# Last stage of a four-layer graph and expert network: where the router's logits and ranks stand, and when each step comes

## What was changed

It touches nothing before the last stage, apart from naming the bank of the rank products in the calls. In the last stage:

- The router's logits go to bank 6 or 7, behind the 128 columns of the down product, one slot after their transposes (`LG_AT`). ScalarE copies them into `LG` (`r_store`, new in its program) when the down product of this bank is done; VectorE's copy is gone. The router's transposes wait for `rd.xt` in place of `rd.st` or `rd.ranks_sb`.
- The rank products go to bank 0, the bank of the input transposes; they wait for both input copies of the group, and the next input transposes wait for the ranks' copy.
- The tables are new: LSTM results in slots 1 to 7, router transposes in slots 10 to 13 and 16 to 19, five of the eight normalisations on VectorE, and GpSimd's steps one to four slots earlier. The second routing begins in slot 32 in place of 30.
- The routing's fifteen steps become fourteen: the second expert is chosen in step 2, two parts of the weights share step 4, and step 3 is empty.

```diff
--- before.py
+++ after.py
@@ -327,12 +328,14 @@
         t_tr, t_x, t_ln, t_rstd = (sem("t_" + n) for n in "transposed added stats rstd".split())
         r_cols = [[b[:, u * BANK:(u + 1) * BANK] for u in range(2)]
                   for b in (xt[1], xn[1][:, :, :].rearrange("p t d -> p (t d)"))]
-        T_AT = {1: 1, 2: 2, 4: 3, 6: 4, 7: 5, 8: 6, 10: 7}
-        XN_ACT_AT = {9: 0, 11: 2, 17: 4, 19: 5, 21: 6, 23: 7}
-        XN_DVE_AT = {9: 1, 11: 3}
-        R_AT = {12: 0, 13: 1, 14: 2, 15: 3, 22: 4, 24: 5, 25: 6, 26: 7}
-        ROUTE_AT = {1: 16, 2: 30}
-        HOME_FIRST, LN_AT, IN_AT, HOME_MORE, HOME_REST = 24, (2, 7), (28, 52), 29, 72
+        T_AT = {1: 1, 2: 2, 3: 3, 4: 4, 5: 5, 6: 6, 7: 7}
+        XN_ACT_AT = {7: 0, 9: 2, 15: 7}
+        XN_DVE_AT = {8: 1, 10: 3, 12: 4, 13: 5, 14: 6}
+        R_AT = {10: 0, 11: 1, 12: 2, 13: 3, 16: 4, 17: 5, 18: 6, 19: 7}
+        LG_AT = {i + 1: g for i, g in R_AT.items()}
+        ROUTE_AT = {1: 16, 2: 32}
+        RANK_STEP, RANK_COPY_STEP = 4, 5
+        HOME_FIRST, LN_AT, IN_AT, HOME_MORE, HOME_REST = 24, (2, 6), (27, 48), 29, 68
 
 
         ND2 = NS // 8
@@ -971,6 +973,12 @@
                     ins = act.activation(XR[:, t, 0:D], X[:, q, :], ACT.Identity, scale=RSTD[:, q:q + 1],
                                          bias=NMR[:, q:q + 1])
                 ins.then_inc(rd.xn, 1)
+
+            def r_store(i):
+                g = LG_AT[i]
+                act.wait_ge(d2_y, i - 1)
+                act.activation(LG[:, NH + 4 * g:NH + 4 * g + 4, :],
+                               bank[6 + i % 2][:, P:P + 4 * E].rearrange("p (j e) -> p j e", e=E), ACT.Copy).then_inc(rd.st, 1)
 
             def d2_act(i):
                 g, j = i // 8, i % 8
@@ -984,6 +992,8 @@
                     d2_rows(g, 1)
                 if j == 6 and g + 1 < ND2:
                     d2_rows(g + 1, 0)
+                if i in LG_AT:
+                    r_store(i)
                 if 2 <= i < ROWS_ON_ACT + 2:
                     rows_out(i - 2)
                 if i in XN_ACT_AT:
@@ -991,8 +1001,8 @@
                 for b, at in ROUTE_AT.items():
                     if i == at + 2:
                         route_exp(1, rd, b)
-                    if i == at + 5:
-                        route_copies(1, rd, b)
+                    if i == at + RANK_COPY_STEP:
+                        route_copies(1, rd, b, bank[0])
 
             d2_rows(0, 0)
             d2_rows(0, 1)
@@ -1098,13 +1108,13 @@
                     pe.matmul(bank[2 + c][:, :], w1_sb[:, c * P:(c + 1) * P], xt[u][:, 0:BANK],
                               start=True, stop=True).then_inc(r.h, 1)
 
-            def rank(layer, r, b, target=1):
+            def rank(layer, r, b, target):
 
                 m = flat(space[layer, b].mask)
                 n = m.shape[1]
                 pe.wait_ge(r.mask, b + 1)
-                pe.matmul(bank[target][:, 0:n], before[:, :], m, start=True, stop=True)
-                pe.matmul(bank[target][:, n:2 * n], ones[:, :], m, start=True, stop=True).then_inc(r.ranks, 1)
+                pe.matmul(target[:, 0:n], before[:, :], m, start=True, stop=True)
+                pe.matmul(target[:, n:2 * n], ones[:, :], m, start=True, stop=True).then_inc(r.ranks, 1)
 
             def b1_transposes(b):
                 pe.wait_ge(rb.xn, b // 2 + 1)
@@ -1397,25 +1407,26 @@
                     r = R_AT[i]
                     if r == 0:
                         pe.wait_ge(t_x, 2 * NGH)
-                    elif r == NGH // 2:
-                        pe.wait_ge(rd.ranks_sb, 2)
                     else:
-                        pe.wait_ge(rd.st, NGH + r)
+                        pe.wait_ge(rd.xt, NGH + r)
                     r_transposes(1, r, bank[1])
                 d2_up(i, j, g % 2, g, i < 2)
                 if j == 2 and g > 0:
                     d2_transposes(g, 1)
-                if j == 6 and g + 1 < ND2:
-                    d2_transposes(g + 1, 0)
                 if i in T_AT:
                     pe.wait_ge(t_x, NGH + T_AT[i])
                     t_transposes(1, T_AT[i], bank[1])
-                if i in R_AT:
-                    r_logits(1, R_AT[i], bank[1], 0)
                 for b, at in ROUTE_AT.items():
-                    if i == at + 4:
-                        pe.wait_ge(rd.st, NGH + b * (NGH // 2))
-                        rank(1, rd, b)
+                    if i == at + RANK_STEP:
+                        pe.wait_ge(d2_xt, 2 * g + 2)
+                        rank(1, rd, b, bank[0])
+                    if i == at + RANK_STEP + 2:
+                        pe.wait_ge(rd.ranks_sb, b + 1)
+                if j == 6 and g + 1 < ND2:
+                    d2_transposes(g + 1, 0)
+                if i in LG_AT:
+                    pe.wait_ge(d2_yo, i - 3)
+                    r_logits(1, LG_AT[i], bank[6 + j % 2], P)
                 if i >= 2:
                     d2_down(i - 2, j, er[0], i < 4)
@@ -2087,19 +2098,21 @@
                     p.second()
                 elif step == 2:
                     p.keys(1)
-                elif step == 3:
                     p.chosen(1)
-                elif step in (4, 5, 6):
-                    p.weights(step - 4)
-                elif step in (7, 8, 9):
-                    p.counts(step - 7)
-                elif step == 10:
+                elif step == 4:
+                    p.weights(0)
+                    p.weights(1)
+                elif step == 5:
+                    p.weights(2)
+                elif step in (6, 7, 8):
+                    p.counts(step - 6)
+                elif step == 9:
                     p.places()
-                elif step in (11, 12):
-                    p.rows(step - 11)
-                elif step == 13:
+                elif step in (10, 11):
+                    p.rows(step - 10)
+                elif step == 12:
                     p.table()
-                elif step == 14 and p.b == 1:
+                elif step == 13 and p.b == 1:
                     p.carries()
 
             for part in range(3):
@@ -2117,8 +2130,6 @@
                                       ALU.mult).then_inc(d2_m, 1)
                     if i in T_AT:
                         t_add(1, T_AT[i], bank[1])
-                    if i in R_AT:
-                        r_store(1, R_AT[i], 1, bank[1])
                     if i == ROWS_ON_ACT + 2:
                         dve.wait_ge(d2_yo, ROWS_ON_ACT)
                     if i >= ROWS_ON_ACT + 2:
@@ -2130,7 +2141,7 @@
                     if i in XN_DVE_AT:
                         r_norm(1, XN_DVE_AT[i], rd_xn_dve)
                     for b, at in ROUTE_AT.items():
-                        if at <= i < at + 15:
+                        if at <= i < at + 14:
                             d2_route(in_d[b], i - at)
                     if 4 <= j < 7 and g + 1 < ND2:
                         d2_slots(g + 1, j - 4)
```

More of the change, by code:

```diff
@@ L255, in build @@
         NG = NTILE // 4
+        NGH = NG // HALVES
         Ht = [view(R2, u * KH * BANK, KH, BANK) for u in range(2)]
@@ L445, in known_below @@
             return isinstance(g, int) and g < n
-        NGH = NG // HALVES
         NXH = NX // HALVES
@@ L830, in b1_part_copy, with route_copies @@
                 act.activation(part_sb[b % 2], bank[6][:, :], ACT.Copy).then_inc(b1_part_sb, 1)
-            def route_copies(layer, r, b, source=1):
+            def route_copies(layer, r, b, source):
                 w = space[layer, b]
@@ L835, in route_copies @@
                 act.wait_ge(r.ranks, b + 1)
-                act.activation(flat(w.rank), bank[source][:, 0:n], ACT.Copy)
-                act.activation(flat(w.tot), bank[source][:, n:2 * n], ACT.Copy).then_inc(r.ranks_sb, 1)
+                act.activation(flat(w.rank), source[:, 0:n], ACT.Copy)
+                act.activation(flat(w.tot), source[:, n:2 * n], ACT.Copy).then_inc(r.ranks_sb, 1)
             def route_exp(layer, r, half):
@@ L868, in _ @@
                     if c == 2 and p in CHOICE_TURNS:
-                        route_copies(0, rb, CHOICE_TURNS[p])
+                        route_copies(0, rb, CHOICE_TURNS[p], bank[1])
                     if c >= 2 and p + 1 < NA:
@@ L887, in body @@
                     if first:
-                        route_copies(0, rb, 2, 7)
+                        route_copies(0, rb, 2, bank[7])
                         route_exp(0, rb, 2)
@@ L949, in _ @@
                     if half > 0 and n == 8:
-                        route_copies(1, rd, 0)
+                        route_copies(1, rd, 0, bank[1])
                 act.wait_ge(l_h, (half + 1) * NL)
@@ L1187, in _ @@
                 if p in CHOICE_TURNS:
-                    rank(0, rb, CHOICE_TURNS[p])
+                    rank(0, rb, CHOICE_TURNS[p], bank[1])
                 if p + 1 < NA:
@@ L1211, in b2_pe @@
                 if first:
-                    rank(0, rb, 2, 7)
+                    rank(0, rb, 2, bank[7])
                 elif known_below(g, 2):
@@ L1340, in _ @@
```

(2 more changed lines are left out.)

## The program it belongs to

```python
def _L1_ffn_ref(x, router_w, w1, w2, w3):
    logits = flat @ router_w.T
    probs = jax.nn.softmax(logits, axis=-1)
    topk_probs, topk_idx = jax.lax.top_k(probs, TOP_K)
    topk_probs = topk_probs / (jnp.sum(topk_probs, axis=-1, keepdims=True) + 1e-09)
    onehot = jax.nn.one_hot(topk_idx, N_EXPERTS, dtype=flat.dtype)
    gates = jnp.einsum('nk,nke->ne', topk_probs, onehot)
    h1 = jnp.einsum('nc,ehc->neh', flat, w1)
    h3 = jnp.einsum('nc,ehc->neh', flat, w3)
    h = jax.nn.silu(h1) * h3
    y = jnp.einsum('neh,ech->nec', h, w2)
    out = jnp.einsum('ne,nec->nc', gates, y)
    return out.reshape(B, T, C)
```

## Where the time went without the edit

| | us |
|---|---|
| median of 3 runs | 1126.43 |
| lowest, highest run | 1121.11, 1127.13 |
| span of the profiled execution | 1120.3 |
| the profiled execution's own time | not listed apart from the three runs |
| TensorE (PE) busy | 1007.3 (90%) |
| VectorE (DVE) busy | 602.7 (54%) |
| ScalarE (ACT) busy | 543.0 (48%) |
| GpSimd (POOL) busy | 507.0 (45%) |
| mean granted TensorE clock | 0.965 of full speed |

### Profiler output for the unedited kernel

The page is one execution under the profiler, slowest core; times in us unless marked ns, Lnnn a source line. Parts: engine busy times, 40 slices in busy tenths (PEclk is TensorE's granted clock), DMA queues, the critical chain, the costliest instruction groups (busy, mean ns, idle before and its releaser), DMA issues.

```text
span 1120.3 us, 17902 instructions
## 1 busy us (share of the span) xinstructions
PE 1007.3 (90%) x5432; PEld 711.0 (63%) x5433; DVE 602.7 (54%) x1834; ACT 543.0 (48%) x1016; POOL 507.0 (45%) x939
## 2 busy tenths in 40 slices
PE   4788978899998899999999899998979999999981
PEld 2333423577776644664586346546878999999981
DVE  6965697501156355564765675435435754444464
ACT  4567855434443386665335756644454532332320
POOL 5751366760562620000131027771622767777763
PEclk9799999899999999999999999999989999999996
DMA  9850001242343100000000002116444777786878
GB/s 278 345 230 1 1 20 60 68 127 71 92 111 85 39 19 3 1 0 1 1 1 1 1 23 83 49 47 183 151 142 136 227 239 241 241 274 229 315 282 264
DMA packets 98151, 131.15 MB, mean 117 GB/s; under 512 B 12130, under 2 KB 67986, under 8 KB 97170
## 3 DMA queue, kind: packets, MB, share of 16 engines
q1 hardware_dynamic: 85522, 104.11, 29.1%
q0 software_dynamic: 12544, 25.98, 7.0%
HBM read 85.47 MB, written 44.58 MB: 116 GB/s over the span
## 4 chain that ended last, share of the span: by engine, by line
PE 71%; DVE 17%; ACT 5%; issue 3%; POOL 2%; DMA 1%; DVEq 0%; POOLq 0%; SPq 0%; ACTq 0%
PE bank L1373 15%; PE bank L1347 14%; PE bank L1354 9%; PE bank L1383 7%; PE bank L1223 5%; PE bank L1098 5%; PE bank L1263 2%; PE bank L1291 2%; PE bank L1363 1%; PE bank L1280 1%; DVE sb_R L1469 1%; PE bank L1064 1%; PE bank L1252 1%; DVE sb_R L1499 1%; DVE sb_R L1507 1%
## 5 line engine op out<-in xcount | busy, mean ns | idle before, releaser
L1347 PE MATMUL bank<-sb_R,sb_wih_sb 128*128 128x512 f32 (+2 forms) x504 | 200.1, 547 | 5.3 <-ACT sb_XS L837 3.8
L943 ACT ACTIVATE sb_R<-bank,sb_lb_sb 128x512 f32<-128x512 f32 (+2 forms) x252 | 152.2, 634 | 73.3 <-PE bank L1354 67.1
L706 POOL DMA_INDIRECT expert_out<-sb_R,sb_slot_row x136 | 134.4, 988 | 98.7 <-ACT sb_R L962 52.8
L2116 DVE TENSOR_TENSOR sb_R<-sb_R,bank 114x384 f32<-114x384 f32 x136 | 75.3, 554 | 162.1 <-PE bank L1383 152.7
L1347 PEld LDWEIGHTS bank<-sb_R,sb_wih_sb 128*128 128x128 f32 x504 | 95.7, 191 | 102.2 <-issue 80.3
L982 ACT ACTIVATE sb_R<-bank 114x384 f32<-114x384 f32 x136 | 66.7, 490 | 176.7 <-PE bank L1373 176.6
L1383 PE MATMUL bank<-sb_BIG,sb_R 114*128 x816 | 115.0, 277 | 0.3 <-DVE sb_R L2051 0.2
L1354 PE MATMUL bank<-sb_R,sb_whh_sb 128*128 128x512 f32 (+2 forms) x288 | 111.2, 529 | 1.0 <-DVE sb_R L2011 1.0
L613 POOL TENSOR_TENSOR sb_ln_p<-sb_ST 128x8 f32<-128x8 f32 (+2 forms) x14 | 3.3, 236 | 227.4 <-DVE sb_ST L1584 158.5
L1383 PEld LDWEIGHTS bank<-sb_BIG,sb_R 114*128 114x128 f32 x816 | 102.7, 193 | 0.6 <-issue 0.6
L1373 PE MATMUL bank<-sb_xt,sb_BIG 128*114 128x128 f32 x816 | 101.6, 275 | 0.0
(11 more groups left out here) (297 smaller groups left out, 1711.4 us busy)
## 6 DMA issues: line engine op xcount, KB each, us to landing
sb_BIG<-up_t SPq DMA_DIRECT2D x68, 342.0 KB, 5.5
sb_wih_sb<-up_t SPq DMA_DIRECT2D x34, 342.0 KB, 4.9
sb_whh_sb<-up_t SPq DMA_DIRECT2D x34, 342.0 KB, 3.8
sb_XS<-expert_in SPq DMA_DIRECT2D x17, 528.0 KB
expert_in<-sb_R SPq DMA_DIRECT2D x17, 512.0 KB, 6.1
sb_R<-expert_out SPq DMA_DIRECT2D x7, 1024.0 KB, 9.5
sorted_in<-sb_R SPq DMA_DIRECT2D x9, 512.0 KB, 5.4
sb_XS<-sorted_in SPq DMA_DIRECT2D x18, 256.0 KB, 3.2
```

Of the source, the lines that this page charges most:

```text
L706: pool.indirect_dma_start(out=expert_out, out_offset=bass.IndirectOffsetOnAxis(ap=slot_row[:, i:i + 1], axis=0), in_=yd[i // 8 % RING][:, ...
L943: act.activation(gb[s][k][:, 0:c], bank[4 * s + k][:, 0:c], funcs[k], bias=lb_sb[:, (p - 1) * GATES + k:(p - 1) * GATES + k + 1]).then_inc ...
L1347: mm = pe.matmul(bank[4 * s + k][:, 0:c].rearrange("p (w b) -> p w b", b=GH), wih_sb[:, p - 1, k * P:(k + 1) * P], xin, start=True, stop=( ...
L2116: dve.tensor_tensor(hm[j % 2][0:HC, :], sl[j % 2][0:HC, :], bank[3 + 2 * (j % 2)][0:HC, 0:KU * P], ALU.mult).then_inc(d2_m, 1)
```

## On the chip

Run time went down by 1.6%.

The changed kernel takes 1107.57 us (median of 4 runs, 1100.82 to 1109.24); the kernel before, beside it on the same chip, 1124.41 us (1121.11 to 1127.13). The ratio is 0.984, interval 0.981 to 0.987: 1.6% shorter, clear of the scatter of the runs. Run again beside the last three experiments it took 1103.94 us against 1124.91, ratio 0.982 (0.978 to 0.986).

The account below looks back on a forecast made before the run. TensorE was taken to bound the last stage. Gains of 17.8 us less 0.8, 0.1 and 0.2 give 16.7, plus 3.3 at the end: 20.0 off 1126.43, so 1106.4 us; range 1098.5 to 1114.5.

Parts of the forecast that it names:

- The waits of the transposes, logits and ranks: Last stage, up to slot 47: TensorE's router waits for copies and mask go, 4.1 + 1.4 + 4.0 + 2.3 us.
- The low clock: Last stage, up to slot 47: rows slowed by the lower clock and restarts behind stops go, 6.0 us gained.
- Transposes in a row: Input transposes in two slots running wait for VectorE's add: 0.27 us each, three more pairs, 0.8 us lost.
- The exponential: Second routing: ScalarE's exponential with its table loads delays the multiplication before slot 37; 0.1 us charged.
- The fifth rival: Exponential step priced by the page, 2.66 us per table change: slot 37 waits 2.8 us, total 1109.1; chance 0.02.
- VectorE's places and table: VectorE's routing steps: waits of 0.7 us before slot 28 and 1.8 before slot 47, 2.5 against 2.6: no change.
- The tail: After TensorE's end: earlier GpSimd thresholds clear its backlog, nothing stands before the last row; 3.3 us gained, bounds 0 and 4.6.
- the four signs named in the prediction: No router-transpose or rank-product waits; full clock slots 2-47; slot 47 17 us earlier; last row within 1 us of products' end.
- VectorE as the bound of each slot (1): Slots 16 to 45: VectorE holds each routing slot by 0.3 us more; gain 11, 1115.4 us; chance 0.15.
- Transposes waiting for ScalarE (2): Router's transposes wait for ScalarE's copy as they did for VectorE's; gain 7.6, 1118.8 us; chance 0.08.
- GpSimd's queue (3): Slots 28 to 93: slow GpSimd rows stop TensorE for 31 us, 1137.4 us; decides from 1.50 a row; chance 0.03.
- DMA takes it back (4): Near 1069.5, TensorE stops behind loads with DMA engines full, so the gain is waited there: about 1123; chance 0.06.

Follow-up runs that it names:

- the last three experiments: Changed kernel with VectorE's long routing steps cut up, with loads of finished rows put between weight loads, and with both edits: 1101.93, 1098.53 and 1096.07 us.
- after: The changed kernel with the whole change, against the kernel before: 1107.57 us, ratio 0.984; the second time 1103.94 us, ratio 0.982.
- the two runs on thresholds: GpSimd's thresholds 48 and 68 alone in the kernel before, ratio 0.998; thresholds 52 and 72 put back in the changed kernel, ratio 0.983.

## Review

### Why the prediction was right

Forecast 1106.4 us, measured 1107.57 and, again, 1103.94. That the first is so close is in part luck: the forecast took 20.0 off a median of 1126.43, while the kernel before now took 1124.41 and the gain was 16.8 (21.0 the second time). The stage from slot 0 on, which leaves out where it happens to begin, is 17.8 us shorter in the first profile and 20.5 in the second. In the first, 1.4 more than forecast up to slot 47, 1.0 less in the tail and 2.7 lost from there to TensorE's end, behind two stops, which no term stood for, partly cancel. The mechanism held, and most of the terms. By its steps:

- **The waits of the transposes, logits and ranks.** 4.1 + 1.4 + 4.0 + 2.3 = 11.8 us were to go. TensorE's idle time in slots 0 to 46 fell by 14.5 - 2.7 = 11.8. Putting back two parts brought back about their shares: 6.0 us of waits with the old bank, 3.8 with the old place of the mask. The 2.3 us for the ranks' copy were not put back by themselves.
- **The low clock.** 6.0 us were to go, 0.8 to come for the transposes in a row, net 5.2. TensorE's busy time fell by 6.4, 1.2 more. The term counted, behind a stop at full clock, only transposes as slow to restart. The chain of before has other rows of that kind: logits behind a stop took 1.06 in place of 0.79 (800.91 against 806.96), at two places (0.5 us with the second); rank products after their waits 0.46 in place of 0.22, at two places (0.5 us). What they add up to, 1.0 us, is about what is missing; the match was worked out afterwards and not tested by itself.
- **Transposes in a row.** 0.8 us. In after six groups take 0.71 to 0.72, in before three, as said. The 0.27 for each was 0.72 from a timeline less 0.44 from the chain, where the timeline has 0.60 for plain ones; but from slot to slot it comes out: with such a group the up products at 781.96 and the next ones at 784.66 are 2.70 us apart, in place of 1.31 + 0.44 + 0.67 = 2.42.
- **ScalarE's copy of the logits at nothing.** Held: 0.20 us each, and no wait of TensorE for it.
- **The exponential.** 0.1 us was charged, for slot 37 of the second routing, and 0.15 is what TensorE stood there. In the chain of after it goes back to the two table loads and not to VectorE's queue, whose multiplication had itself waited 1.59 us for the silu:

```profile
862.57 0.95 ACT L844
864.19 1.28 ACT L990
866.71 1.54 PE bank L1383 x12
```

  Both table loads of the first routing, with the exponential and the copy between them:

```profile
825.69 1.28 ACT L844 ACT_TABLE_LOAD   x1
826.98 0.31 ACT L844 ACTIVATE sb_R<-sb_R 128x128 f32<-128x128 f32 x1
827.20 0.58 ACT L901 ACTIVATE sb_xn<-bank 128x512 f32<-128x512 f32 x1
827.79 1.28 ACT L990 ACT_TABLE_LOAD   x1
829.09 0.49 ACT L990 ACTIVATE sb_R<-bank 114x384 f32<-114x384 f32 x1
```

  The second load starts 0.01 us behind the copy, and the silu 0.02 behind the load. The fifth rival, by the page "ScalarE: Activation LUTs" of the Trainium skill (section "What ACT_TABLE_LOAD costs"), asked for about 1.4 us more per load; these rows leave no room for it. TensorE did not wait here, and in the second routing it waited 0.15 us and not 2.8.
- **VectorE's places and table.** 0.7 us before slot 28 and 1.8 before slot 47 were worked out; 0.61 and 1.84 were measured. That these two are VectorE's own queue was shown by cutting the steps up.
- **The low clock behind the 1.84 us stop.** The prediction had no term for it, because before a stop of 2.19 us in that place had none. It costs 1.6 to 1.7 us (160.61 against 158.97) in some executions. The first profile of after had it. Behind the stop before slot 124 both first profiles had the low clock, and it held 1.0 us more of rows in after (34.83 against 33.80). That is why 18.15 us gained up to slot 47 are 15.4 at TensorE's end.
- **The tail.** 3.3 us forecast; 2.3 in the change's profile, 2.2 and 2.3 in the two runs on thresholds. The step that failed is "nothing stands before the last row". Before the last slots GpSimd is indeed idle, 0.78 us before the row at 1082.93. But the last up products are at 1081.08, and the down products of the last three slots follow each other without any between them:

```profile
1081.08 1.48 PE L1383 MATMUL bank<-sb_xt,sb_whh_sb 128*114 128x128 f32 x12
1082.39 1.72 PE L1393 MATMUL bank<-sb_BIG,sb_R 114*128 x12
1084.41 0.93 PE L1393 MATMUL bank<-sb_BIG,sb_R 114*128 x6 [0.30 <-DVE sb_R L2062]
```

  The last rows become ready closer together than GpSimd issues them, and one of them takes 1.53 us. So the last one leaves 2.66 us after the end, not under 1. Of the four signs named in the prediction this one was wrong; the waits gone and the clock at full speed held up to the stop before slot 47, and slot 47 came 18.15 us earlier, where some 17 was said.
- **The rivals.** VectorE as the bound of each slot (1): no, three waits in 47 slots, one of them ScalarE's. Transposes waiting for ScalarE (2): none. GpSimd's queue (3): its rows during slots 28 to 122 have a mean of 0.96 us, with the 0.30 between two of them the 1.26 of the earlier trace rows, far from the 1.50 from which it decides; no wait for rows. DMA takes it back (4): the stop before slot 124 is no longer than it was (2.77 and 2.92 in the two profiles of after against 3.08), so nothing was given back there. That it was there in both kernels and could be had as well, the prediction did not ask.
- **The range.** Its upper end, 1114.5, is not worked out in the text: half of rival 1's 9 us on top of 1112.6 would be 1117.1. Nothing measured hangs on it.

### What to carry to other kernels

When a tuned stage has many short stops, look for consumers that share a bank, give each its own and leave a whole slot between producer and use, and price the stops at more than their length: here 11.8 us of stops went together with 6.4 us of slow rows. Follow a wait back further than its releaser: rank products that waited for VectorE's mask waited in truth for ScalarE's exponential. Then look at the one queue that every load passes: four large loads that nobody needs soon, put ahead of a small one, cost about 3 us of standing and up to 2.8 more at the low clock, and reordering them cost nothing that a profile shows. And a profile of one execution has the clock's luck in it: compare stretch by stretch with a second profile of the same kernel before a difference of 2 or 3 us is put down to an edit.

### What the runs showed of the hardware

- The same stop doesn't always lower the granted clock. The 1.84 us stop before slot 47 was followed by the low clock in three profiles (both of after and the one with the logits in bank 1, slots 47 to 122: 160.6) and not in two (old thresholds, loads interleaved: 158.97, 158.96); in the kernel before, 2.19 us in that place was not (1.54 for the up products). The stop of 2.8 to 3.1 us before slot 124 was followed by it in five (slot 123 to the last product: 33.7 to 34.8) and not in three (32.1). Under the old order of the logits a stop of 0.82 us was enough once (799.98, up products 2.45) and did nothing six microseconds later (805.93, 1.31). What decides is left open here; no run varied it.
- GpSimd's issue of a row is 0.96 us on average in slots 28 to 122. Where VectorE adds 128x1024 tiles (1.22 us each) most take 1.21 to 1.53 us in after, though the one at 1088.00 took 0.96 during such additions. That fits the Trainium skill, page "GPSIMD Engine Reference", section "1. Specifications", by which the two engines share their interfaces to SBUF when a VectorE instruction has two inputs there; that this is the cause was not tested, and the row at 1088.00 doesn't show it.
